# Weight preparation of a token tower put in another order among its first steps

## The edit

All pieces of work stay; their place in the programs of three engines changes.

- ScalarE: the first a_hi now comes ahead of the centring of the attention weight. The two low halves of lora_r go from ahead of all centring to ahead of the last chunk. wf_deq (scale_weight) was made two chunks at the top of step 0 and two at the top of step 1; now it is one chunk in step 0 ahead of lo_t, two in step 1 ahead of lo_t, one at the top of step 2. The copies wf_hi go from the top of step 2 to behind q_t of that step.
- VectorE: the second half of the rasters, and the rounding of chunks 0 and 1, go from ahead of the first a_t to behind it (step -2) and to the top of step 0. Rounding of chunks 2 and 3 is divided between step 0 and the top of step 1. The wf_lo pieces go from the top of step 2 to ahead of h1 in that step.
- TensorE: the first attention pass waits for wa_hi alone, wa_lo is waited for ahead of the second pass. The transposition of the second pair's LoRA rows goes from the end of step -1 into step 0, behind the first pass. The 16 transpositions of wf_deq go from the top of step 2 to behind that step's first attention pass.

```diff
@@ -281,11 +281,6 @@
                     last = act.activation(wf_v[:, o, b * P:(b + 1) * P], wf_in[:, o, b * P:(b + 1) * P], ACT.Copy,
                                           scale=wf_gain[:, o * KC + b:o * KC + b + 1])
                 last.then_inc(wf_v_ready, 1)
-            act.wait_ge(lorab_lo, 1)
-            for u in range(2):
-                act.activation(lora_r[u][64:128, :], lora_bl[64:128, :], ACT.Copy, scale=of_tile[64:128, u:u + 1])\
-                   .then_inc(lorab_ready, 1)
-
             def scale_weight(chunks):
                 for o in chunks:
                     act.wait_ge(wf_q_ready, o + 1)
@@ -332,6 +327,14 @@
 
                     wait(act, both_ready[1], t - 1)
                     act.activation(q_t[t % 2][:].rearrange("p c t -> p (c t)"), qt_ps[:], ACT.Copy).then_inc(qt_ready, 1)
+                if i == 0:
+                    scale_weight(range(1))
+                if i == 1:
+                    scale_weight(range(1, 3))
+                if i == 2:
+                    for c in range(KC):
+                        act.wait_ge(wf_turned, c + 1)
+                        act.activation(wf_hi[:, c, :], turn_ps[c][:], ACT.Copy).then_inc(wf_hi_ready, 1)
                 t = i + 1
                 if exists(t):
                     wait(act, rest_ready, t + 1)
@@ -345,24 +348,25 @@
                         act.activation(ffn_ps[t % 2][s][:], ffn_ps[t % 2][s][:], ACT.Copy, scale=ratio[t % 2][:, s:s + 1])\
                            .then_inc(scaled[s], 1)
 
+            def centre_weight(chunks):
+                for o in chunks:
+                    act.wait_ge(wa_summed, o + 1)
+                    act.activation(wa_in[:, o, :], wd_in[:, o, :], ACT.Identity, bias=wa_sum[:, o:o + 1],
+                                   scale=-float(D)).then_inc(wa_centred, 1)
+
             def before(i):
-                if i == -2:
-                    for o in range(KC):
-                        act.wait_ge(wa_summed, o + 1)
-                        act.activation(wa_in[:, o, :], wd_in[:, o, :], ACT.Identity, bias=wa_sum[:, o:o + 1],
-                                       scale=-float(D)).then_inc(wa_centred, 1)
                 if i == -1:
+                    centre_weight(range(KC - 1))
+                    act.wait_ge(lorab_lo, 1)
+                    for u in range(2):
+                        act.activation(lora_r[u][64:128, :], lora_bl[64:128, :], ACT.Copy, scale=of_tile[64:128, u:u + 1])\
+                           .then_inc(lorab_ready, 1)
+                    centre_weight(range(KC - 1, KC))
                     for c in range(KC):
                         act.wait_ge(wa_turned, c + 1)
                         act.activation(wa_hi[:, c, :], turn_ps[c][:], ACT.Copy, scale=-1.0 / D).then_inc(wa_hi_ready, 1)
-                if i == 0:
-                    scale_weight(range(2))
-                if i == 1:
-                    scale_weight(range(2, KC))
                 if i == 2:
-                    for c in range(KC):
-                        act.wait_ge(wf_turned, c + 1)
-                        act.activation(wf_hi[:, c, :], turn_ps[c][:], ACT.Copy).then_inc(wf_hi_ready, 1)
+                    scale_weight(range(3, KC))
 
             for i in range(FIRST, LAST + 1):
                 before(i)
@@ -388,14 +392,32 @@
                 return pe.matmul(ffn_ps[t % 2][s][:], q_t[t % 2][:, b, :], wf_lo[:, b, :], start=False, stop=last,
                                  skip_group_check=True)
 
+            def turn_a(pr):
+
+                wait(pe, h0_ready, 2 * pr)
+                wait(pe, a_rep_ready, pr + 1)
+                pe.transpose(lora_ps[:, 0:P], a_rep[:].rearrange("p s r -> p (s r)"), ident[:]).then_inc(at_turned, 1)
+
+            def turn_second():
+                pe.wait_ge(wf_deq_ready, KC)
+                for c in range(KC):
+                    pe.wait_ge(wa_lo_ready, c + 1)
+                    for o in range(KC):
+                        last = turn(wf_deq, o, c)
+                    last.then_inc(wf_turned, 1)
+
             def step(i):
                 if exists(i):
                     if i == 0:
-                        pe.wait_ge(wa_lo_ready, KC)
+                        pe.wait_ge(wa_hi_ready, KC)
                     wait(pe, hi_ready, i + 1)
 
                     wait(pe, h1_ready, i)
                     attention(i, 0)
+                if i == 0:
+                    turn_a(1)
+                if i == 2:
+                    turn_second()
                 t = i + 1
                 if exists(t):
                     wait(pe, h0_ready, t + 1)
@@ -406,6 +428,8 @@
                                          is_transpose=True, start=(c == 0), stop=False, skip_group_check=True)
                     last.then_inc(ht_ready, 1)
                 if exists(i):
+                    if i == 0:
+                        pe.wait_ge(wa_lo_ready, KC)
                     attention(i, 1)
                 t = i - 2
                 if exists(t):
@@ -446,12 +470,9 @@
                     for s in range(2):
                         wait(pe, scaled[s], t + 1)
                         second(t, s, 2 * s + 1, True).then_inc(both_ready[s], 1)
-                if i % 2 == 1 and exists(i + 3):
-                    pr = (i + 3) // 2
-
-                    wait(pe, h0_ready, 2 * pr)
-                    wait(pe, a_rep_ready, pr + 1)
-                    pe.transpose(lora_ps[:, 0:P], a_rep[:].rearrange("p s r -> p (s r)"), ident[:]).then_inc(at_turned, 1)
+
+                if i % 2 == 1 and exists(i + 3) and i != -1:
+                    turn_a((i + 3) // 2)
 
             def before(i):
                 if i == -2:
@@ -461,13 +482,6 @@
                             last = turn(wa_in, o, c)
                             if o == KC - 1:
                                 last.then_inc(wa_turned, 1)
-                if i == 2:
-                    pe.wait_ge(wf_deq_ready, KC)
-                    for c in range(KC):
-                        pe.wait_ge(wa_lo_ready, c + 1)
-                        for o in range(KC):
-                            last = turn(wf_deq, o, c)
-                        last.then_inc(wf_turned, 1)
 
             for i in range(FIRST, LAST + 1):
                 before(i)
@@ -584,8 +598,16 @@
                     wait(dve, power_ready, t + 1)
                     dve.tensor_scalar(raster[:], power[:], LIFT, RASTER_FLOOR, ALU.mult, ALU.max)\
                        .then_inc(raster_ready, 1)
+                if i == -2:
+                    raster_weight(range(2, KC))
                 if i == 0:
-                    round_weight(range(2, KC))
+                    round_weight(range(2, 3))
+                if i == 2:
+                    for c in range(KC):
+                        dve.wait_ge(wf_hi_ready, c + 1)
+                        dve.scalar_tensor_tensor(out=wf_lo[:, c, :], in0=turn_ps[c][:], scalar=1.0,
+                                                 in1=wf_hi[:, c, :].bitcast(F32), op0=ALU.mult, op1=ALU.subtract)\
+                           .then_inc(wf_lo_ready, 1)
                 if exists(i):
 
                     wait(dve, stored[i % H1], 16 * (i // H1))
@@ -612,20 +634,16 @@
                         dve.scalar_tensor_tensor(out=wd_in[:, o, :], in0=wa_in[:, o, :], scalar=1.0, in1=wd_in[:, o, :],
                                                  op0=ALU.mult, op1=ALU.add, accum_out=wa_sum[:, o:o + 1])\
                            .then_inc(wa_summed, 1)
-                    raster_weight(range(2, KC))
-                    round_weight(range(2))
                 if i == -1:
                     for c in range(KC):
                         dve.wait_ge(wa_hi_ready, c + 1)
                         dve.scalar_tensor_tensor(out=wa_lo[:, c, :], in0=turn_ps[c][:], scalar=-1.0 / D,
                                                  in1=wa_hi[:, c, :].bitcast(F32), op0=ALU.mult, op1=ALU.subtract)\
                            .then_inc(wa_lo_ready, 1)
-                if i == 2:
-                    for c in range(KC):
-                        dve.wait_ge(wf_hi_ready, c + 1)
-                        dve.scalar_tensor_tensor(out=wf_lo[:, c, :], in0=turn_ps[c][:], scalar=1.0,
-                                                 in1=wf_hi[:, c, :].bitcast(F32), op0=ALU.mult, op1=ALU.subtract)\
-                           .then_inc(wf_lo_ready, 1)
+                if i == 0:
+                    round_weight(range(2))
+                if i == 1:
+                    round_weight(range(3, KC))
 
             for i in range(FIRST, LAST + 1):
                 before(i)
```

## The program it belongs to

```python
# x: 16 x 512 token ids, so 8192 rows of 512 floats in h
h = embed_weight[x] + 2.0 * (lora_A[x] @ lora_B)          # lora_A: 8000 x 16
h = h + layernorm(h) @ (W + delta_W).T                    # 512 x 512, fp32
# per block of 128 numbers: s = max(abs(block)) / 448; block -> fp8 e4m3 -> fp32, times s
h = h + quant_dequant(layernorm(h)) @ quant_dequant(weight).T
```

## Where the time went without the edit

| what | value |
|---|---|
| time, median of 3 | 424.07 us |
| profiled execution: its time / its span | 423.76 us / 421.9 us |
| TensorE busy | 390.9 us (93%) |
| VectorE, GpSimd, ScalarE busy | 88%, 82%, 79% |
| TensorE's share of the chain that ended last | 88% |
| TensorE busy in 20 to 30, 30 to 40, 40 to 50 us | 6.68, 6.68, 10.00 of 10 us |
| granted TensorE clock there, as a share of full speed | 0.66, 1.00, 0.83 |
| TensorE busy and clock in 200 to 250 us | 50.00 of 50 us, 1.00 |
| last chunk of attention weight summed on VectorE | starts at 16.92 us, when its DMA has landed |
| rasters and rounding of second weight on VectorE behind it | 17.53 to 21.47 us |
| first attention product on TensorE / that of tile 3 | starts at 26.42 / 48.00 us |

### One profiled run, no edit

One profiled execution on the slowest core, in us unless ns is written; L12 is line 12 of the kernel. 1 busy time (PEld: TensorE's weight loads), 2 busy tenths in 40 slices (PEclk: granted clock), 3 DMA queues, 4 the chain that ended last, 5 costly groups with the idle time before them and its releaser, 6 DMA issues.

```text
span 421.9 us, 7720 instructions
## 1 busy us (share of the span) xinstructions
PE 390.9 (93%) x1984; PEld 308.0 (73%) x1984; DVE 372.9 (88%) x977; ACT 333.0 (79%) x722; POOL 347.6 (82%) x365
## 2 busy tenths in 40 slices
PE   0376999999999999999999999999999999999974
PEld 0355777777787777877778777777778777787752
DVE  4766899999999999999999999999999999999884
ACT  3866888888888888888888888888888888888862
POOL 6436689998899988998899988999899988897561
PEclk9969999999999999999999999999999999999988
DMA  8601132332333322332333323333232323332111
GB/s 224 206 26 29 26 101 77 103 92 86 101 78 103 93 86 95 84 98 84 101 86 93 99 81 101 78 102 93 87 103 76 102 84 96 96 83 76 50 50 75
DMA packets 18435, 38.02 MB, mean 90 GB/s; under 512 B 3416, under 2 KB 4440, under 8 KB 18392
## 3 DMA queue, kind: packets, MB, share of 16 engines
q0 software_dynamic: 7168, 17.31, 17.5%
q1 hardware_dynamic: 11088, 19.96, 12.5%
q10 hardware_dynamic: 136, 0.26, 0.3%
HBM read 20.74 MB, written 16.78 MB: 89 GB/s over the span
## 4 chain that ended last, share of the span: by engine, by line
PE 88%; DVE 5%; DMA 2%; SPq 1%; issue 1%; ACT 1%; POOL 1%; DVEq 0%; POOLq 0%
PE y_ps L381 41%; PE ffn_ps L386 14%; PE ffn_ps L388 13%; PE ht_ps L405 7%; PE lora_ps L426 4%; PE qt_ps L417 4%; PE ht_ps L433 3%; DMA wd_in<-in_L_attn_delta_W_dram 2%; PE lora_ps L454 1%; SPq L200 1%; DVE h L530 1%; PE ffn_ps L376 1%; DVE h L534 1%; DVE h L604 0%; DVE bmax L546 0%
## 5 line engine op out<-in xcount | busy, mean ns | idle before, releaser
L386 PE MATMUL ffn_ps<-wf_hi,q_t 128*128 128x512 f32 x256 | 102.6, 401 | 1.4 <-ACT q_t L334 1.4
L388 PE MATMUL ffn_ps<-wf_lo,q_t 128*128 128x512 f32 x256 | 102.0, 398 | 0.0
L238 POOL DMA_INDIRECT base<-_L_tok_embed_weight_dram,ids x64 | 66.4, 1037 | 19.4 <-issue 19.3
L345 ACT ACTIVATE ffn_ps<-ffn_ps,ratio 128x512 f32<-128x512 f32 x128 | 79.0, 660 | 3.2 <-PE ffn_ps L388 3.2
L339 ACT ACTIVATE lo_t<-ht_ps 128x512 fp32r<-128x512 f32 x64 | 38.4, 600 | 51.9 <-PE ht_ps L433 51.9
L263 POOL TENSOR_TENSOR q<-lifted,raster 128x512 bf16<-128x512 f32 x64 | 74.9, 1171 | 5.0
L259 POOL TENSOR_TENSOR lifted<-v,raster 128x512 f32<-128x512 f32 x64 | 74.2, 1159 | 3.8 <-DVE raster L585 3.7
L231 POOL DMA_INDIRECT a_rows<-in_L_tok_lora_A_dram,ids x64 | 66.6, 1041 | 12.7 <-issue 9.5
L381 PE MATMUL y_ps<-wa_lo,hi_t 128*128 128x512 f32 x256 | 75.6, 417 | 0.0
L381 PE MATMUL y_ps<-wa_hi,hi_t 128*128 128x512 f32 x256 | 73.7, 410 | 1.1 <-DVE h L595 1.1
L254 POOL TENSOR_TENSOR rstd<-var,minus_half 128x2 f32<-128x2 f32 (+1 forms) x67 | 53.2, 794 | 23.1 <-DVE var L558 22.4
(11 more groups left out here) (71 smaller groups left out, 692.4 us busy)
## 6 DMA issues: line engine op xcount, KB each, us to landing
out<-h SPq DMA_DIRECT2D x64, 256.0 KB, 2.0
wf_in<-in_L_ffn_weight_dram SPq DMA_DIRECT2D x4, 256.0 KB, 5.7
wa_in<-in_L_attn_W_dram SPq DMA_DIRECT2D x4, 256.0 KB, 6.8
wd_in<-in_L_attn_delta_W_dram SPq DMA_DIRECT2D x4, 256.0 KB, 8.5
a_rows<-in_L_tok_lora_A_dram,ids POOLq DMA_INDIRECT x64, 3.1
base<-_L_tok_embed_weight_dram,ids POOLq DMA_INDIRECT x64, 3.8
lora_b<-in_L_tok_lora_B_dram ACTq DMA_DIRECT2D x1, 256.0 KB
ids_raw<-in_x_dram SPq DMA_DIRECT2D x1, 32.0 KB, 1.8
```

The source lines that it names most:

```text
L238: pool.indirect_dma_start(base[t % 4][:], None, embed, bass.IndirectOffsetOnAxis(ap=ids[:, t:t + 1], axis=0))\
L345: act.activation(ffn_ps[t % 2][s][:], ffn_ps[t % 2][s][:], ACT.Copy, scale=ratio[t % 2][:, s:s + 1])\
L386: pe.matmul(ffn_ps[t % 2][s][:], q_t[t % 2][:, b, :], wf_hi[:, b, :], start=not last, stop=False, skip_group_check=True)
L388: return pe.matmul(ffn_ps[t % 2][s][:], q_t[t % 2][:, b, :], wf_lo[:, b, :], start=False, stop=last, skip_group_check=True)
```

## Measured

About level: a run takes 0.3% less time than it did.

The changed kernel takes 422.60 us, the median of 20 runs (420.62 to 423.72), against 423.89 us for 20 runs of the kernel before: ratio 0.997, 95% interval 0.9961 to 0.9979. That is 1.3 us faster. The profiled execution took 423.17 us, with a span of 421.4 us.

What follows compares the result with a forecast made beforehand. From 48 us on TensorE was taken as the bound, busy without a gap, so only its earlier idle and low-clock time counted. -1.3 + 1.5 us made about nothing: 424.2 us, 8 times in 10 between 422.3 and 426.2.

Steps and rivals of the forecast that it cites:

- That a_t, the short VectorE instruction in front of the first LoRA product, holds up the start when it stands behind the rasters: Before the first LoRA product: a_t, started at 21.47 us behind rasters and rounding, is no longer what that product waits for.
- How much earlier the first passes start: TensorE, steps 0 and 1: first attention pass at about 24.1 instead of 26.42 us, tile 2's pass nearly 3 us earlier.
- the wait for wa_lo that goes: First attention pass on TensorE: it stops waiting for wa_lo, within the 2.3 us by which it was to start earlier.
- That step 2 gains a wait of about 2.4 us for wf_lo: Step 2, before the second product: TensorE waits about 2.4 us for four copies (2.07 us) and a last subtraction (0.69).
- That TensorE's clock falls behind that wait and takes 1.5 us: Behind the second weight instead of ahead of it: the new 2.4 us gap brings the low clock, some 1.5 us.
- the +1.5 us: Term of the sum: time added by TensorE's low clock level behind the new gap, some 1.5 us.
- The -1.3 us: Term of the sum: tile 3's pass starts near 46.7 instead of 48.00 us, 1.3 us earlier.

## Review

### Why the forecast of no change was wrong

The time, 422.60 us, lies near the lower end of the range I gave (422.3 to 426.2), but I forecast no change, 424.2 us, and the kernel became 1.3 us faster. The main cause of the 1.3 us: the first steps run earlier. With the old order of step 2 kept and only the steps before it changed, the kernel took 420.09 us, 3.8 us under the kernel before. The new order of step 2 then gives 2.5 us of that back (422.60 against 420.09 us), and 1.3 us are left. Put into the old kernel alone, that order made it 3.7 us slower, 427.60 us.

- **That a_t, the short VectorE instruction in front of the first LoRA product, holds up the start when it stands behind the rasters: right.** It started at 17.12 instead of 21.47 us. With the rasters and the first rounding put back ahead of it, everything else as changed, tile 0's pass came about 2.2 us later (less the landing of a DMA) and the median was 424.25 us, 1.65 us over the changed kernel. That the start moves is shown; that all of the 1.65 us come from it is not, as five of the twelve runs took 422.08 to 422.80 us, with a higher mean clock than the other seven.
- **How much earlier the first passes start: the step that failed, by size.** I put tile 0's first pass 2.3 us earlier and the end of step 1 nearly 3 (I wrote tile 2's pass, but that one also moved from behind the 16 transpositions of the second weight to ahead of them). They were 3.37 and 4.62 us earlier. In that profile the last weight chunk landed 0.44 us earlier, which I count as chance, as the change leaves the loads alone; so 2.9 and 4.2 are the change's. The first h0 (tile 0's rows with the LoRA product added), which I put 1.3 to 2 us earlier, was 2.57 earlier (2.13 less landing). The pass gained 0.8 us more than that, and I had put this part to the wait for wa_lo that goes. The first two lines below show another cause: in the kernel before, the pass at 26.42 us stood behind the transposition of the second pair's LoRA rows, which waited for the second h0, while wa_lo was done at 25.56. That moving this transposition behind the pass brought the 0.8 us fits the trace; it was not tried alone. Between tile 0's pass and the end of step 1 it was again 1.25 us less than before (11.81 us against 13.06), partly through shorter waits, 0.79 and 1.67 us against 1.07 and 2.18.
- **That step 2 gains a wait of about 2.4 us for wf_lo: right.** It was 2.25 us. With the four wf_hi copies moved into 2.68 us in which ScalarE was idle while TensorE turned the second weight, the wait was gone and the time was 419.57 us, 3.0 us under the changed kernel.
- **That TensorE's clock falls behind that wait and takes 1.5 us: it did not in the changed kernel's profile.** I had the low level, 1.2 GHz, behind the second weight instead of ahead of it, so the 16 transpositions at the full level, 2.4 GHz, and tile 3's pass at 46.7 us. In the profile it started at 46.14 with the transpositions at the low level (3.46 us for 16) and the matmuls behind the wait at the full one. The kernel before had the low level on the transpositions as well, at the same price of 1.7 us (there 3.12 - 1.97 and 1.72 - 1.16, here 3.46 - 1.97 and 0.81 - 0.60, each against the same work at the full level). So between these two profiles the clock changed nothing, and the +1.5 us was wrong as a term. The -1.3 us ahead of it does not follow from the steps that I wrote down: nearly 3 us earlier and a wait of 2.4 us leave about 0.6. The rest is part of a saving from the clock that I did not write out, and that did not come either. That one wrong term of the clock takes back part of the other, and so keeps the forecast near, is luck. The order itself, which my steps put at 0.6 us, is worth 1.3 us, because the first steps gain more than I gave them.

The kernel before, in front of tile 0's first pass, TensorE and then VectorE:

```profile
26.29 0.47 PE L454 MATMUL lora_ps<-ident,a_rep 128*128 128x128 f32 x1 [0.48 <-DVE h L604]
```

```profile
23.08 2.48 DVE L620 SCALAR_TENSOR_TENSOR wa_lo<-ffn_ps,wa_hi 128x512 fp32r<-128x512 f32 x4
```

Granted clock (last but two) in stretches of 2 us, the changed kernel, and then the kernel with the rasters back ahead of a_t. Columns: stretch, length, busy us of TensorE, of its weight loads, of VectorE, ScalarE, GpSimd (with counts), clock, DMA share, GB/s.

```profile
36.00:38.00 2.00, 1.96 (x11) 1.84 (x11) 1.40 (x5) 1.59 (x5) 1.53 (x3) 0.61 0.06 2
38.00:40.00 2.00, 2.00 (x13) 2.00 (x11) 1.48 (x4) 0.00 (x0) 1.56 (x3) 0.54 0.36 94
...
44.00:46.00 2.00, 0.90 (x4) 0.76 (x5) 2.00 (x5) 0.61 (x3) 0.77 (x2) 1.00 0.40 93
46.00:48.00 2.00, 2.00 (x13) 1.65 (x12) 0.54 (x3) 2.00 (x4) 0.00 (x0) 1.00 0.11 41
```

```profile
36.00:38.00 2.00, 1.35 (x6) 0.85 (x7) 0.59 (x2) 2.00 (x8) 1.77 (x3) 1.00 0.00 0
38.00:40.00 2.00, 2.00 (x19) 2.00 (x20) 1.67 (x5) 1.32 (x4) 1.70 (x2) 1.00 0.11 2
...
44.00:46.00 2.00, 0.85 (x2) 0.71 (x3) 2.00 (x5) 0.54 (x2) 1.69 (x2) 0.83 0.09 3
46.00:48.00 2.00, 2.00 (x6) 1.57 (x5) 0.38 (x2) 1.52 (x3) 0.51 (x2) 0.50 0.37 100
```

Both kernels have nearly the same two gaps, 1.67 and 2.25 us in the first, 1.73 and 2.25 us in the second. Between 34 and 52 us, the first kernel falls to the low level after the first gap, the second after the second gap, as I had expected of the change. So the length of a gap did not settle which one the clock answers to. What does was not tried and stays open.

### What to carry to other kernels

At the start of a pipeline, put the one short instruction that releases the longest chain ahead of long pieces that are needed only later: here a 0.34 us instruction behind 4 us of rasters and rounding cost about 2.2 us at the first pass and, with the clock's part not separated, 1.65 us of time. When a block of work is moved behind something else on one engine, follow its result through the next engines as well: the transpositions moved well, their copies moved too far, and the new order took back 2.5 of the 3.8 us won ahead of it. Judge an order by the start of a late tile's pass in the trace, less what a DMA's landing gave, and test its parts one at a time.

### What the runs showed of the hardware that I had not expected

- In each of the six traces the clock goes to the low level exactly once between 34 and 52 us, though the kernels have one or two gaps of 1.67 to 2.25 us there. Four have it on the transpositions, which then take 3.12 to 3.63 us; two behind the second gap, with the transpositions at 1.91 and 1.97 us. Either place costs about 1.5 us: the transpositions 1.5 (3.46 - 1.97; 1.7 with the matmuls behind them), the second product and tile 3's step 1.4 (from the second product to tile 4's pass 8.45 us against 7.01).
- The Trainium skill, "TensorE: Matmul & The Clock Gate", section "What's actually happening", says that the same kernel can show a different number of matmuls at the low level from run to run, since the phase of the clock's monitor at the kernel's start differs. The runs agree in that the mean granted clock of the changed kernel's 20 runs was between 0.980 and 0.996; how many matmuls that is, and what part the phase has, no run shows, as repeated traces of one kernel were not taken.
- In the first 30 us the granted clock of a profile can miss the low level. Tile 0's first pass took 1.91 us in the changed kernel and 1.09 in the kernel with the first steps alone, yet both profiles have the clock at 1.00 there. The durations are the better witness, and a mean clock over a run can lack that stretch.
- The last weight chunk was ready between 15.74 and 16.92 us in the six traces, with the same loads issued. That spread of 1.18 us is nearly as large as the effect that was measured.
